# State-space step: transposes behind the gate products, scaling behind the gated tile

### What does this kernel compute?

```python
proj = layernorm(x) @ in_proj_w.T                # gate, hs, B, C, dt for 32 heads of 128 channels
gate, hbc, dt = split(proj)
hs, B, C = split(silu(conv4(hbc) + conv_b))      # causal depthwise conv along the tokens
dt = softplus(dt + dt_bias)
X = hs * dt                                      # the "scaling" of this document
y = ((C @ B.T) * decay) @ X + D * hs             # per head, within and between chunks
h = y * silu(gate)
x = x + norm_w * rmsnorm_in_groups_of_4_heads(h) @ out_proj_w.T
```

### Which lines change?

On TensorE the four transposes of head k-1 move from behind the hs projection to behind the gate projection, directly ahead of y. The early output tile of step 0 and the gate projection so come ahead of them. On VectorE the scaling of the turned tile moves from between the convolution and the xs operation to behind the gated tile (sg), ahead of the variance and of h. The operations themselves are unchanged.

```diff
@@ -912,8 +912,16 @@
                             pe.wait_ge(x_part_ld[q], 32)
                         j = 2 * (s % HPG)
                         in_proj(pe, b_hs[s % 2], *weights(j), sh.x_hi, sh.x_lo, q).then_inc(hs_ok, 1)
+                    for u, i in tiles(EARLY, g, s, first):
+                        project(g, u, s, i, tail)
                     if prev1:
                         g1, s1 = back(g, s, 1, NS)
+                        after(pe, lo_ok, nth("w", 2 * (s1 % HPG) + 1, g1) + 1)
+                        if known(first, s, 2):
+                            pe.wait_ge(sg_ok, k - 1)
+                        j = 2 * (s1 % HPG) + 1
+                        in_proj(pe, b_gate, *weights(j), sh.x_hi, sh.x_lo, s1 // HPG).then_inc(gate_ok, 1)
+                    if prev1:
                         pe.wait_ge(xs_ok, k)
                         if known(first, s, 2):
                             pe.wait_ge(xt_ok, k - 1)
@@ -921,14 +929,6 @@
                             mm = pe.transpose(b_turn[:, i * P:(i + 1) * P], xs[:, s1 % 4, i * P:(i + 1) * P],
                                               sh.ident[:, :])
                         mm.then_inc(turn_ok, 1)
-                    for u, i in tiles(EARLY, g, s, first):
-                        project(g, u, s, i, tail)
-                    if prev1:
-                        after(pe, lo_ok, nth("w", 2 * (s1 % HPG) + 1, g1) + 1)
-                        if known(first, s, 2):
-                            pe.wait_ge(sg_ok, k - 1)
-                        j = 2 * (s1 % HPG) + 1
-                        in_proj(pe, b_gate, *weights(j), sh.x_hi, sh.x_lo, s1 // HPG).then_inc(gate_ok, 1)
                     if known(first, s, 2) and not (tail and s >= 2):
                         s2 = (s - 2) % NS
                         pe.wait_ge(xt_ok, k - 1)
@@ -1115,17 +1115,6 @@
                                                      scalar=sh.convp[:, bass.ds(j, 1), CTAPS - 1 - d], in1=o,
                                                      op0=ALU.mult, op1=ALU.add).then_inc(conv_ok, 1)
                     prev1 = known(first, s, 1) and not (tail and s >= 1)
-                    if prev1:
-                        g1, s1 = back(g, s, 1, NS)
-                        j1, t1 = head(g1, s1), tokens(g1, s1)
-                        dve.wait_ge(turn_ok, k)
-                        if known(first, s, 3):
-                            dve.wait_ge(y_ok, k - 2)
-
-                        dve.tensor_tensor(xt[:, s1 % 2, :, :], b_turn[:, :].rearrange("p (t c) -> p t c", c=P),
-                                          sh.dt_half[:, bass.ds(j1, 1), t1:t1 + NT].rearrange(
-                                              "p a t -> p (a t)").unsqueeze(2).broadcast_to([P, NT, P]),
-                                          ALU.mult).then_inc(xt_ok, 1)
                     if not tail:
                         dve.wait_ge(tanh_ok, k + 1)
                         dve.scalar_tensor_tensor(out=xs[:, s % 4, :], in0=xs[:, s % 4, :], scalar=1.0,
@@ -1133,9 +1122,20 @@
                     for u, i in tiles(EARLY, g, s, first):
                         add(s, u, i, tail)
                     if prev1:
+                        g1, s1 = back(g, s, 1, NS)
                         dve.wait_ge(gtanh_ok, k)
                         dve.scalar_tensor_tensor(out=sg[:, s1 % 2, :], in0=sg[:, s1 % 2, :], scalar=1.0,
                                                  in1=b_gate[:, :], op0=ALU.add, op1=ALU.mult).then_inc(sg_ok, 1)
+                    if prev1:
+                        j1, t1 = head(g1, s1), tokens(g1, s1)
+                        dve.wait_ge(turn_ok, k)
+                        if known(first, s, 3):
+                            dve.wait_ge(y_ok, k - 2)
+
+                        dve.tensor_tensor(xt[:, s1 % 2, :, :], b_turn[:, :].rearrange("p (t c) -> p t c", c=P),
+                                          sh.dt_half[:, bass.ds(j1, 1), t1:t1 + NT].rearrange(
+                                              "p a t -> p (a t)").unsqueeze(2).broadcast_to([P, NT, P]),
+                                          ALU.mult).then_inc(xt_ok, 1)
                     u = stats(g, s, first)
                     if u is not None:
                         dve.wait_ge(var_ok, u + 1)
```

More of the change, by code:

```diff
@@ L1117, in step @@
                     prev1 = known(first, s, 1) and not (tail and s >= 1)
+                    if not tail:
+                        dve.wait_ge(tanh_ok, k + 1)
+                        dve.scalar_tensor_tensor(out=xs[:, s % 4, :], in0=xs[:, s % 4, :], scalar=1.0,
+                                                 in1=cb[:, :], op0=ALU.add, op1=ALU.mult).then_inc(xs_ok, 1)
+                    for u, i in tiles(EARLY, g, s, first):
+                        add(s, u, i, tail)
                     if prev1:
                         g1, s1 = back(g, s, 1, NS)
+                        dve.wait_ge(gtanh_ok, k)
+                        dve.scalar_tensor_tensor(out=sg[:, s1 % 2, :], in0=sg[:, s1 % 2, :], scalar=1.0,
+                                                 in1=b_gate[:, :], op0=ALU.add, op1=ALU.mult).then_inc(sg_ok, 1)
+                    if prev1:
                         j1, t1 = head(g1, s1), tokens(g1, s1)
@@ L1128, in step @@
                                           ALU.mult).then_inc(xt_ok, 1)
[L1129 to L1134, removed]
-                    if prev1:
-                        dve.wait_ge(gtanh_ok, k)
-                        dve.scalar_tensor_tensor(out=sg[:, s1 % 2, :], in0=sg[:, s1 % 2, :], scalar=1.0,
-                                                 in1=b_gate[:, :], op0=ALU.add, op1=ALU.mult).then_inc(sg_ok, 1)
                     u = stats(g, s, first)
```

### Where does the old version spend its time?

How to read it: one execution, slowest core, us unless ns; L and a number is a source line. 1 busy time by engine, 2 the same in 40 slices (tenths; PEclk the granted TensorE clock), 3 DMA queues, 4 the chain that set the end, 5 groups by cost and what they waited for, 6 DMA issues and landing times. The chain is left out here.

```text
span 2170.3 us, 28737 instructions
## 1 busy us (share of the span) xinstructions
PE 2029.4 (94%) x9864; PEld 1545.8 (71%) x9864; DVE 1465.9 (68%) x2205; ACT 1258.8 (58%) x2499; POOL 886.8 (41%) x691
## 2 busy tenths in 40 slices
PE   5898978999999999999999999999996899995898
PEld 4676867888888888888888888888884333331677
DVE  5787866777766776777776776777674777761653
ACT  3455547566666665665665765765661577774432
POOL 1233333453553543543553543644543123321542
PEclk9999999999999999999999999999998799998899
DMA  4142224131232221235421223221214768853433
GB/s 159 51 151 76 85 96 150 54 83 55 58 101 88 60 77 56 63 127 160 122 73 44 74 81 91 81 66 46 84 44 119 207 188 226 221 158 93 147 94 101
DMA packets 197839, 222.97 MB, mean 103 GB/s; under 512 B 17984, under 2 KB 124608, under 8 KB 197440
## 3 DMA queue, kind: packets, MB, share of 16 engines
q1 hardware_dynamic: 197264, 220.36, 34.5%
q10 hardware_dynamic: 432, 0.79, 0.2%
HBM read 176.53 MB, written 44.56 MB: 102 GB/s over the span
## 5 line engine op out<-in xcount | busy, mean ns | idle before, releaser
L1114 DVE SCALAR_TENSOR_TENSOR s_cb<-b_hs,convp,s_cb 128x510 f32<-128x510 f32 (+2 forms) x384 | 286.8, 747 | 328.0 <-ACT s_cb L995 317.8
L1064 POOL TENSOR_TENSOR s_h_lo<-s_hf,s_h_hi 128x512 fp32r<-128x512 f32 x128 | 170.1, 1329 | 399.0 <-ACT s_h_hi L1004 398.8
L995 ACT ACTIVATE s_cb<-b_hs,convp 128x512 f32<-128x512 f32 x128 | 99.3, 776 | 327.0 <-PE b_hs L173 319.3
L1622 DVE TENSOR_REDUCE x_mx<-x_b_s 128x1 f32<-128x512 f32 x256 | 168.3, 685 | 86.6 <-PE x_b_s L1453 86.2
L983 ACT ACTIVATE s_lm<-s_csl,cs 128x128 f32<-128x128 f32 x512 | 199.8, 390 | 0.0
L1557 ACT ACTIVATE x_pt<-x_b_t 128x512 f32<-128x512 f32 x256 | 148.6, 597 | 75.4 <-PE x_b_t L1466 71.7
L1049 POOL TENSOR_TENSOR s_w_lo<-s_raw,s_w_hi 128x512 fp32r<-128x512 f32 x64 | 98.9, 1565 | 144.5 <-ACT s_w_hi L964 144.5
L897 PE MATMUL s_b_out<-s_o_hi,s_h_hi 128*128 128x512 f32 x504 | 149.5, 419 | 6.8 <-DVE acc L1102 6.8
L940 PE MATMUL s_b_y<-s_lm,s_xt 128*128 128x256 f32 x512 | 152.3, 379 | 0.0
L1453 PEld LDWEIGHTS x_b_s<-x_stack_k,x_stack_q 96*128 96x128 f32 x256 | 51.3, 201 | 136.2 <-DVE x_mx L1622 103.8
L1453 PE MATMUL x_b_s<-x_stack_k,x_stack_q 96*128 96x512 f32 x256 | 123.6, 491 | 24.8 <-DMA x_stack_k<-key_hi 13.8
(11 more groups left out here) (250 smaller groups left out, 5085.1 us busy)
## 6 DMA issues: line engine op xcount, KB each, us to landing
s_csl<-decay_rows SPq DMA_DIRECT2D x128, 256.0 KB, 3.7
s_raw<-in_winT SPq DMA_DIRECT2D x124, 256.0 KB, 4.2
s_raw<-in_woutT SPq DMA_DIRECT2D x64, 256.0 KB, 4.2
cbt_rows<-b_cbt SPq DMA_DIRECT2D x16, 768.0 KB, 4.1
s_cbt<-cbt_rows SPq DMA_DIRECT2D x32, 384.0 KB, 5.1
b_raw<-in_winT SPq DMA_DIRECT2D x36, 256.0 KB, 4.9
x_stack_q<-query_hi SPq DMA_DIRECT2D x32, 256.0 KB, 5.9
m_raw<-in_gu SPq DMA_DIRECT2D x32, 256.0 KB, 3.1
```

Source lines behind the costliest of these rows:

```text
L1064: pool.tensor_tensor(h_lo[:, s2 // HPG, s2 % HPG, :], hf[:, s2 % 2, :], h_hi[:, s2 // HPG, s2 % HPG, :].bitcast(F32), ALU.subtract).then_i ...
L1114: dve.scalar_tensor_tensor(out=o, in0=two(b_hs[s % 2][:, :])[:, :, 0:S - d], scalar=sh.convp[:, bass.ds(j, 1), CTAPS - 1 - d], in1=o, op0= ...
L1622: dve.tensor_reduce(mx[:, j, i:i + 1], b_s[m % 2][:, :], AX_X, ALU.max).then_inc(max_ok, 1)
```

### What were the times without the change?

| | |
|---|---|
| time, median of 3 runs | 2171.69 us (2169.29 to 2172.12) |
| the profiled execution's own time | 2172.05 us |
| its span | 2170.3 us |
| PE (TensorE matmul) | 2029.4 us busy, 94% |
| PEld (weight loads, overlap PE) | 1545.8 us, 71% |
| DVE (VectorE) | 1465.9 us, 68% |
| ACT (ScalarE) | 1258.8 us, 58% |
| POOL (GpSimd) | 886.8 us, 41% |
| PE busy in 400 to 600 us, inside the state-space stage | 198.55 of 200 us, granted clock 1.00 |
| PE busy in 1000 to 1200 us | 198.41 of 200 us, granted clock 1.00 |
| DVE busy in 1000 to 1200 us | 139.59 of 200 us |

### What was expected?

The prediction took TensorE, with its in-order queue, as the limit in the state-space loop; +6 + 16.5 - 4 gave about +19 us, 2190 us, range 2177 to 2199.

### Faster or slower?

The edit hardly moved the run time (+0.36%).

The changed kernel takes 2178.85 us (median of 8 runs, 2175.5 to 2180.71) against 2171.78 us before in the same session: ratio 1.0036, interval 1.0027 to 1.0045, or 7.1 us more. The profiled execution has a span of 2178.6 us.

A forecast was written before the change was run, and what follows sets the result against it.

The forecast's parts named there:

- The later variance: Step 6 on VectorE: the moved scaling makes the variance about 0.4 us later, delaying the next hs products; 16 x 0.4 = 6 us.
- The accumulation of step 7 comes 0.65 us later: Turn of a round: the early output tile waits for step 7's accumulation on VectorE, claimed about 0.65 us later, 15 times.
- the 16.5 us: Turn of a round: later accumulation plus transposes (0.45) paid after the early output tile's wait; 15 x 1.1 = 16.5 us.
- The transposes, 0.45 us, no longer fill that wait: Turn of a round on TensorE: the transposes (0.45 us) are paid after the wait for step 7's accumulation, 15 times.
- The cheaper place next to y: TensorE, transposes behind the gate products: an estimated gain of 0.03 us a step, 4 us over 127 steps.
- VectorE has over 2 us to spare in the other steps: State-space loop, steps other than step 6 and the turn of a round: VectorE has over 2 us to spare.

### Why the prediction had the direction right and the size wrong

The change was forecast to cost 18.5 us and cost 7.1 (2178.85 against 2171.78). **The main cause of the loss** is the place of the four transposes in step 0 of each round, 5.8 us: they used to fill a wait of TensorE for VectorE's accumulation, and now stand behind it and cost 0.41 us in each of 14 steady rounds. With these transposes alone put back the kernel took 2170.99 us, level with before and 7.9 us less than the changed one. A second cause of nearly the same size is VectorE's new order in the first and last rounds, 5.3 us. Against both stands a gain of 4.1 us, the cheaper place of the transposes in the other steps. In the profiles they add up: +5.8 (step 0's transposes over 14 rounds), -4.1 (the same rounds with them put back, 82.64 against 82.93 us), +4.25 in the beginning of the stage and +1.1 in its tail make +7.0 us.

1. *The later variance makes the hs products behind step 6 wait 0.4 us more, 16 times, 6 us.* The delay came as said, 0.43 us in the round that was predicted from, but in the steady rounds it was not paid: this step had the wait right and its cost wrong. With VectorE's new order alone the round stayed at 82.93 us. Two waits stood in one chain: the early output tile waits for the accumulation of step 7, which hangs on ScalarE and GpSimd and not on those hs products, so when TensorE arrives later it waits less. Moving the variance back ahead of the scaling gave back 0.36 us at the variance (0.71 to 0.35), and the early tile then waited 0.6 us more (0.55 to 1.14). With GpSimd's work of step 7 cut down, so that the early tile did not wait, the same later variance did cost 0.34 us a round.

2. *The accumulation of step 7 comes 0.65 us later, 15 times, about 10 of the 16.5 us.* This step failed. It came at the same 8.29 us behind the convolution: the product of h and the gate behind the scaling took 0.82 instead of 1.42 us. In both kernels it ends 0.55 us behind GpSimd's sum of squares, which overlaps it, and that sum ends 5.86 us behind the convolution; a later start only shortens the overlap. That the sum holds it was not shown by a run without the sum, but the 0.55 us stand in every steady round of all eight kernels profiled. The row with 1.42 us against 0.69 in other steps was in the trace of before. In the last round of the stage, where that product took 0.69 us in both kernels, the accumulation did come 0.56 us later behind the hs products (11.65 against 11.09 us), and the early tile waited 2.23 us instead of 1.18.

3. *The transposes, 0.45 us, no longer fill that wait and are paid, 15 times, the rest of the 16.5 us.* Right: 0.44 us in the timeline, 0.41 us a round by putting them back.

4. *The cheaper place next to y saves 0.03 us a step, 4 us.* The common step gained 0.07 us (10.01 to 9.94), and since the step ahead of a wait gains nothing, 0.31 us a round, 4.3 us over 14. TensorE's half of the change with step 0 left alone took 2168.09 us, 3.3 less than before. The sum was right, by two errors that cancel.

5. *VectorE has over 2 us to spare in the other steps.* True of the steps with an output tile. The first round has steps without one, 7.2 to 7.3 us of TensorE instead of 10.0. There VectorE's work and the 0.70 us wait for the tanh take 7.07 us where its work had taken 6.5, so VectorE, which is behind from the start, no longer catches up. At step 6 TensorE's variance sums wait 2.28 us instead of 0.81, the granted clock stays at 0.50 for longer behind that, and the next early tile waits 1.30 us where no wait was listed. VectorE's new order alone costs 4.8 us up to the second round and 1.0 in the tail, and 5.7 us in the time (2177.08 against 2171.4). The prediction had no term for this.

So the steady rounds cost 1.7 us where the sum had put nearly all of its 18.5, and the ends cost 5.3 us where it had put nothing of their own.

The Trainium skill says in its page "SBUF — State Buffer", section "Who interferes with whom", of VectorE's `tensor_tensor` that "with both inputs in SBUF it **contends with GpSimd's reads**". The traces agree: the lm product, both inputs in SBUF, takes 0.95 us alone and 2.04 beside GpSimd's subtraction (0.95 again with that subtraction cut), while the scaling, with one input in PSUM, stays between 677 and 687 ns in all its 128 instances of either kernel.

### What carries over to other kernels?

Two delays on one engine's path add up only if nothing between them waits for a third engine: follow what releases the second wait before you multiply by the number of rounds. Read what a wait costs from the starts on both sides of it and not from its idle time alone, which here was 0.38 of 0.63 us. An instruction that stands in a wait is free, and moving it out costs its whole length, even when its new place is cheaper by itself; look for the one step in a loop where the order differs. Read slack also in the first and last rounds, whose steps are shorter.

### What did the hardware show that was not expected?

Four 128x128 float32 transposes hold TensorE 0.44 us, and fp32r products behind them pay a little more: from the transposes to the next group behind the gate products it was 3.20 us (1003.31 to 1006.51) with the transposes first and 2.72 + 0.44 = 3.16 us with them last. Together with a slightly shorter output tile (2.83 against 2.85 us) this is the 0.07 us of a step, within the rounding of these starts.

An operation stretched by GpSimd shows its wait as busy time: VectorE's product of h and the gate is listed with 1.42, 0.82 or 0.69 us for the same work, and where it is stretched it ends 0.55 us behind GpSimd's sum of squares. VectorE's busy time rose by 19 us with no work added: in the new order the lm product is listed with 2.04 instead of 0.95 us in 46 of 128 steps, where it was 15 before, each time beside an operation of GpSimd.
